# Cross-attention probabilities turned ten blocks a row tile, padding masks added on four row tiles, and new borders of the neighbouring stages

## What was changed

- The probabilities of a row tile are cut at 128 columns: two banks of four blocks of 128, and one bank of two blocks of 104, each the 52 remaining columns of two neighbouring head groups. That is ten transposes instead of 12, and the third copy has half the columns. Values and sum matrices are laid out to match.
- Layer 0's mask is cut into three groups of keys (25, 26, 26). Each row tile has 12 mask matmuls of about 26 rows, on the rows of the score matmul of the same head group, instead of four of 77 rows. The mask arrives in that layout, and ScalarE makes its bfloat16 form in three copies where VectorE made it in one.
- Gated linear attention: the gated output is transposed unnormed and multiplied with a centred `wout` (mean over rows taken off, `ln_w` in it); the factor of each token is applied where the product is added to X. LN_GLA is gone. The work goes by units of two token tiles (u = 0 to 3); units 2 and 3 and their norms and queries run inside the first rounds of layer 0's cross-attention.
- The products of the decays are made in a loop of their own ahead of the scaled keys.
- The table of the sigmoid is loaded earlier; two PSUM copies of each batch go from ScalarE to VectorE; input transfers are ordered anew.
- LN_F0's statistics of batch 1, the key masks, the values of layer 1 and the rows of the last dispatch move to other places; the numbers of filling matmuls (`warm`) change.

```diff
-ROWS = -(-GK // NJ)
-JROWS = [min(ROWS, GK - j * ROWS) for j in range(NJ)]
+REST = GK - 2 * P
+JROWS = [P, P, 2 * REST]
...
+NBLK = 2 * NG + NG // 2
+MKEYS = ((0, 25), (25, 51), (51, KEYS))
+MC = len(MKEYS)
+MN = 26
...
+def block_at(j, k):
+
+    return NG * j + k if j < 2 else 2 * NG + k // 2
+
+
+def mask_at(j, k):
+
+    return 2 * j + k % 2
...
 FILL_START = 16
-FILL_GLA = (10, 3, 4, 3, 4)
-FILL_ROUTING = (6, 4, 6)
+FILL_GLA = (5, 2, 5, 4, 7)
+FILL_ROUTING = (6, 4, 3)
...
+            for b in range(B):
+                pool.wait_ge(s.f_ready, b + 1)
+                for lv in range(1, LEVELS):
+                    if lv > 1:
+                        pool.wait_ge(s.tot_step, totalled(lv - 1, b))
+                    t = total(lv - 1, b).rearrange("p (n two) -> p n two", two=2)
+                    pool.tensor_tensor(total(lv, b), t[:, :, 0], t[:, :, 1], ALU.mult).then_inc(s.tot_step, 1)
             for lv in range(1, LEVELS):
...
+            act.preload_act_table_set("sigmoid_and_others")
...
+            act.activation(wln[:, :], ea("wout"), ACT.Copy, scale=ea("lnw")).then_inc(s.w_ln, 1)
...
+            act.wait_ge(s.masks_in, 48)
+            for c in range(MC):
+                act.copy(maskT0[:, c, :], padmask_sb[:, c * NT * P // 4:(c + 1) * NT * P // 4].bitcast(U8)).then_inc(s.maskT, 1)
...
-            for b in range(B):
-                ln_rstd(LN_GLA, b)
-                ln_out(LN_GLA, b, scale=ea("lnw"))
...
+            def gla_rstd(u):
+
+                act.wait_ge(s.g_moments, u + 1)
+                act.activation(glogvar[:, 2 * u:2 * u + 2], gmoments[:, 2 * u:2 * u + 2, 1], ACT.Ln, bias=tiny[:, 0:1]).then_inc(s.g_logvar, 1)
+                act.wait_ge(s.g_logvar, u + 1)
+                act.activation(grstd[:, 2 * u:2 * u + 2], glogvar[:, 2 * u:2 * u + 2], ACT.Exp, scale=-0.5).then_inc(s.g_rstd, 1)
+
+            def gla_turned(u):
+
+                act.wait_ge(s.og_T, u + 1)
+                act.copy(pair(g1T, u), bank[4][:, 0:2 * P]).then_inc(s.ogT_ready, 1)
+
...
+            def gated(u):
+
+                dve.wait_ge(s.o_ready, u + 1)
+                dve.wait_ge(s.gate_ready, u // 2 + 1)
+                dve.tensor_tensor(pair(og, u), bank[O_BANK[u]][:, 0:2 * P], pair(gate, u), ALU.mult).then_inc(s.og_ready, 1)
+
...
+            def add_gla(u):
+
+                dve.wait_ge(s.p_out, u + 1)
+                dve.wait_ge(s.g_rstd, u + 1)
+                for j in range(2):
+                    t = 2 * u + j
+                    last = dve.scalar_tensor_tensor(out=X[:, t, :], in0=bank[OUT_BANK[u]][:, j * P:(j + 1) * P],
+                                                    scalar=grstd[:, t:t + 1], in1=X[:, t, :], op0=ALU.mult, op1=ALU.add)
+                last.then_inc(s.x_gla, 1)
...
+            for u in range(2):
+                gated(u)
+                gla_moments(u)
             add_gla(0)
-            dve.wait_ge(s.x_gla, 1)
-            ln_moments(LN_X0, 0, X)
+            x0_moments(0)
+            add_gla(1)
             ln_norm(LN_X0, 0, X)
-            add_gla(1)
-            dve.wait_ge(s.x_gla, B)
-            ln_moments(LN_X0, 1, X)
-            ln_norm(LN_X0, 1, X)
+            x0_moments(1)
...
+                        if i == 0:
+                            add_gla(2)
+                            x0_moments(2)
+                            gla_moments(3)
+                        if i == 1:
+                            ln_norm(LN_X0, 1, X)
+                            add_gla(3)
+                            x0_moments(3)
+                        if i == 2:
+                            ln_norm(LN_X0E, 1, X)
+                        if i == 3:
...
-            dve.wait_ge(s.x_res, NPAIR)
-            ln_moments(LN_F0, 1, X)
...
+                            dve.wait_ge(s.x_res, NPAIR)
+                            ln_moments(LN_F0, 1, X)
...
-            for b in range(B):
-                warm(FILL_GLA[b], bank[4])
-                ln(LN_GLA, b)
-                turned(LN_GLA, b)
-                for j in range(TPB):
-                    last = mm(bank[2 * b][:, j * P:(j + 1) * P], tile(nT, b * TPB + j), ea("wout"))
...
+            def gla_turn(u):
+
+                pe.wait_ge(s.level_kept, B * LEVELS)
+                pe.wait_ge(s.og_ready, u + 1)
+                if u:
+                    pe.wait_ge(s.ogT_ready, u)
+                for j in range(2):
+                    last = pe.transpose(bank[4][:, j * P:(j + 1) * P], tile(og, 2 * u + j), ident)
+                last.then_inc(s.og_T, 1)
+
+            def gla_out(u):
+
+                pe.wait_ge(s.ogT_ready, u + 1)
+                pe.wait_ge(s.state_ready, 3 * B)
+                pe.wait_ge(s.w_c, 1)
+                for j in range(2):
+                    last = mm(bank[OUT_BANK[u]][:, j * P:(j + 1) * P], tile(g1T, 2 * u + j), woutc[:, :])
                 last.then_inc(s.p_out, 1)
 
...
-                for k in range(NG):
-                    if l == 0:
-                        last = mm(bank[at + k][:, 0:GK], tile(maskT0, i), hf("maskout", KEYS), start=False)
...
+                    mm(bank[k][:, 0:GK], qT[f, b, t * P:(t + 1) * P], kblk[f, l, b, :], stop=(l == 0))
+                if l == 0:
+                    for c, (lo, hi) in enumerate(MKEYS):
+                        for k in range(NG):
+                            row, n = slice(k * GF, k * GF + hi - lo), hi - lo
+                            last = mm(bank[k][:, 0:GK].rearrange("p (h k) -> p h k", h=GH)[:, :, lo:hi], maskT0[row, c, i * P:(i + 1) * P],
+                                      hf("maskout")[row, :].rearrange("p (h k) -> p h k", h=GH)[:, :, 0:n], start=False, skip_group_check=True)
+                else:
...
-                for k in range(NG):
-                    at = k * GK + j * ROWS
-                    last = pe.transpose(bank[4 + n % 2][0:r, k * P:(k + 1) * P], probs[:, g % 2, at:at + r], ident)
+                for m in range(NG if j < 2 else NG // 2):
+                    k = m if j < 2 else 2 * m
+                    at = k // 2 * 2 * GK + JCOL[j][k % 2]
+                    last = pe.transpose(bank[4 + n % 2][0:r, m * P:(m + 1) * P], probs[:, g % 2, at:at + r], ident)
                 last.then_inc(s.pT, 1)
...
-                    rhs = ptT[n % 2][0:r, NG * j + k, :, :].rearrange("p t q -> p (t q)")
+                    rhs = ptT[n % 2][0:r, block_at(j, k), :, :].rearrange("p t q -> p (t q)")
                     if sums:
-                        m = rowm1[0:r, b, j, :] if l else wk("summask", j * GF, GF)[0:r, :]
+                        m = rowm1[0:r, b, mask_at(j, k), :] if l else wk("summask", mask_at(j, k) * GF, GF)[0:r, :]
...
+            for u in range(2):
+                gla_rows(u)
+            gla_turn(0)
+            gla_rows(2)
+            gla_out(0)
+            gla_turn(1)
+            gla_rows(3)
+            gla_out(1)
+            pe.wait_ge(s.half_in, 16)
+            warm(FILL_GLA[0], bank[7])
             ln(LN_X0, 0)
-            warm(FILL_GLA[3], bank[4])
-            query(0, 0)
-            pe.wait_ge(s.x_gla, B)
-            pe.wait_ge(s.maskT, 1)
-            warm(FILL_GLA[4], bank[4])
-            pe.wait_ge(s.vb_ready, 2 * B)
...
+                    if (l, i) == (0, 2):
+                        pe.wait_ge(s.xq_ready, 2)
+                        warm(FILL_GLA[3], bank[7])
+                    if (l, i) == (0, 3):
+                        turned(LN_X0, 1)
+                        warm(FILL_GLA[4], bank[7])
+                    if i < NT and (l, i) != (1, 1):
+                        scores(l, i)
+
+                    if l == 0:
                         if i == 0:
+                            ln(LN_X0E, 0)
+                            gla_out(2)
+                            query0(1)
+                            gla_turn(3)
+                            warm(FILL_GLA[2], bank[6])
+                        if i == 1:
+                            gla_out(3)
+                        if i == 2:
                             ln(LN_X0, 1)
-                            scores(l, 1)
...
-            dispatch_rows(0, (0, 2))
+            dispatch_rows(0, (0, 3))
             router(1, 1)
             chosen(1)
-            dispatch_rows(0, (2, 3))
+            dispatch_rows(0, (3, TPB))
             slots_of(1)
-            dispatch_rows(0, (3, TPB))
-            dispatch_rows(1, (0, TPB))
```

More of the change, by code:

```diff
@@ L269, in total, with totalled, rows_made @@
             return totals[:, at + b * n:at + (b + 1) * n]
+        def totalled(level, b):
+            return b * (LEVELS - 1) + level
+        def rows_made(b, j, half_):
+            return b * TPB * (1 + half_) + j + 1
         @block.sync
@@ L359, in _ @@
             add_bias(0, 1)
+            pool.wait_ge(s.rowm, 1 + B)
+            for b in range(B):
+                values(1, b)
             pool.wait_ge(s.ffn0_in, 16)
@@ L609, in _, with dispatched @@
             ln_out(LN_X1, 0)
-            query(1, 0)
+            query1(0)
             ln_rstd(LN_ATT, 1)
```

(76 more changed lines are left out.)

300 lines of the change are left out of this document (171 added, 129 removed).

## The program it belongs to

```python
# layer 0
x = x + gla(layernorm(x))       # gated linear attention
x = x + xattn0(ctx, layernorm(x), mask_BxSxS2_bk1)   # 16 heads of 8, 77 keys, mask of each query row
x = x + moe0(layernorm(x))      # 8 experts of 256, gated, top 2
# layer 1
x = x + causal(layernorm(x))    # attention, softmax over the whole matrix
x = x + xattn1(ctx, layernorm(x), mask_Bx1x1xS2_if1) # mask of each key
x = x + moe1(layernorm(x))      # 8 experts of 512, top 2, capacity 80

def gla(x):
    v, q, lg = split(x @ W_in.T)
    q = silu(q); f = sigmoid(lg); k = 1 - f
    # S = f * S + k v^T ;  o = q S   over the 512 tokens
    o = o * sigmoid(x @ W_g1.T @ W_g2.T)
    mu, var = mean(o), variance(o)          # of each token
    return ((o - mu) * rsqrt(var + 1e-5) * ln_w) @ W_out.T

def xattn0(ctx, x, mask):
    q = (x @ Wq + bq) / sqrt(8); k = ctx @ Wk + bk; v = ctx @ Wv + bv
    s = where(mask, -1e18, q k^T)           # of each head: 512 x 77
    return (softmax(s) v) @ Wo + bo
```

## The kernel as it stood

| | before |
|---|---|
| median of three runs | 299.58 us |
| the profiled execution | 299.16 us |
| its span | 296.7 us, 5390 instructions |
| TensorE busy (PE) | 269.8 us, 91% |
| weight loads (PEld) | 208.4 us, 70% |
| VectorE busy (DVE) | 180.2 us, 61% |
| ScalarE busy (ACT) | 138.8 us, 47% |
| GpSimd busy (POOL) | 59.0 us, 20% |
| share of the chain that ended last | PE 67%, DVE 11%, ACT 10%, issue 4%, POOL 4%, DMA 2% |

### One profiled run, no edit

How to read it: one execution, slowest core, us unless ns; L and a number is a source line. 1 busy time by engine, 2 the same in 40 slices (tenths; PEclk the granted TensorE clock), 3 DMA queues, 4 the chain that set the end, 5 groups by cost and what they waited for, 6 DMA issues and landing times.

```text
span 296.7 us, 5390 instructions
## 1 busy us (share of the span) xinstructions
PE 269.8 (91%) x2069; PEld 208.4 (70%) x2074; DVE 180.2 (61%) x503; ACT 138.8 (47%) x259; POOL 59.0 (20%) x75
## 2 busy tenths in 40 slices
PE   7799997868998989999999999888989997999994
PEld 3489984435656667888878988555746565699994
DVE  3437769795568466476663448877758748844322
ACT  2653012348667545353273272547657754244410
POOL 4008983294000100100000000101100013092000
PEclk9999999999999999999999999999999999999999
DMA  7680005500000000000000000940000000000002
GB/s 237 239 347 0 1 2 141 143 3 0 2 0 3 2 0 0 2 0 3 0 0 2 0 0 3 384 182 2 0 2 0 2 2 1 0 2 0 3 0 71
DMA packets 4089, 13.23 MB, mean 45 GB/s; under 512 B 241, under 2 KB 2320, under 8 KB 3680
## 3 DMA queue, kind: packets, MB, share of 16 engines
q1 hardware_dynamic: 2832, 10.43, 9.2%
q0 software_dynamic: 1232, 2.47, 3.0%
HBM read 12.37 MB, written 0.52 MB: 43 GB/s over the span
## 4 chain that ended last, share of the span: by engine, by line
PE 67%; DVE 11%; ACT 10%; issue 4%; POOL 4%; DMA 2%; SPq 0%; DVEq 0%; ACTq 0%; POOLq 0%
PE banks L1052 57%; PE banks L1277 5%; POOL region_a L312 3%; DMA X<-in_x 2%; PE banks L1070 2%; DVE rowmax L916 2%; DVE stats L653 2%; DVE region_c L924 1%; PE banks L1497 1%; ACT region_a L469 1%; ACT nT L408 1%; ACT region_a L497 1%; ACT L578 1%; ACT region_c L510 1%; ACT region_c L469 1%
## 5 line engine op out<-in xcount | busy, mean ns | idle before, releaser
L1052 PE MATMUL banks<-region_a 128*128 128x128 f32 (+3 forms) x316 | 41.7, 281 | 0.9 <-DVE region_a L1037 0.5
L1052 PEld LDWEIGHTS banks<-region_a 128*128 128x128 f32 x316 | 38.8, 191 | 3.7 <-ACT region_a L497 1.0
L578 ACT ACTIVATE region_a<-banks 128x512 f32<-128x512 f32 x32 | 19.0, 597 | 41.8 <-PE banks L1052 41.8
L968 DVE TENSOR_TENSOR region_a<-banks,region_a 128x512 f32<-128x512 f32 x32 | 21.9, 687 | 23.8 <-ACT region_a L578 23.5
L1277 PE MATMUL banks<-early_sb,region_c 128*103 128x128 f32 (+1 forms) x192 | 28.8, 283 | 6.6 <-ACT region_c L469 2.0
L1277 PEld LDWEIGHTS banks<-early_sb,region_c 128*103 128x103 f32 (+1 forms) x192 | 21.9, 155 | 14.7 <-issue 5.4
L1052 PEld LDWEIGHTS banks<-region_b,region_a 128*128 128x128 f32 x256 | 30.9, 192 | 1.8 <-issue 0.5
L1052 PE MATMUL banks<-region_b,region_a 128*128 128x128 f32 x256 | 31.3, 275 | 0.0
L916 DVE TENSOR_REDUCE rowmax<-banks 128x16 f32<-128x1232 f32 x16 | 23.0, 1438 | 10.3 <-PE banks L1052 10.2
L1052 PE MATMUL banks<-xhi,whi 128*128 128x512 f32 x64 | 27.4, 428 | 1.4 <-DVE region_a L968 1.3
L1052 PE MATMUL banks<-xlo,whi 128*128 128x512 f32 x64 | 25.3, 395 | 0.0
(11 more groups left out here) (168 smaller groups left out, 440.2 us busy)
## 6 DMA issues: line engine op xcount, KB each, us to landing
region_e<-in_ffn SPq DMA_DIRECT2D x1, 4096.0 KB, 12.6
region_b<-in_ffn SPq DMA_DIRECT2D x1, 3072.0 KB, 10.2
whi<-in_ffn POOLq DMA_DIRECT2D x1, 2048.0 KB, 8.7
work_sb<-in_work SPq DMA_DIRECT2D x1, 1257.0 KB, 9.4
X<-in_x SPq DMA_DIRECT2D x2, 256.0 KB, 4.7
out<-X SPq DMA_DIRECT2D x2, 256.0 KB, 2.4
early_sb<-in_early SPq DMA_DIRECT2D x1, 448.5 KB, 3.6
region_a<-in_glamask SPq DMA_DIRECT2D x1, 288.0 KB, 7.0
```

The costliest lines, as they stand in the source:

```text
L578: act.activation(gact[:, u % 2, :], bank[2 * (u % 2)][:, :], ACT.Silu).then_inc(s.act, 1)
L968: dve.tensor_tensor(hid[:, i % 2, c, :], bank[2 * (u % 2) + 1][:, :], gact[:, u % 2, :], ALU.mult).then_inc(s.hid, 1)
L1052: return pe.matmul(o, lhsT=l, rhs=r, start=start, stop=stop, **kw)
```

## Timing with the edit

Change in run time: -3.9%.

The changed kernel takes 287.51 us (median of four runs, 286.91 to 288.39) against 299.3 us on the same chip: a ratio of 0.9612, 95% interval 0.9571 to 0.9653. The time is inside the range; the likeliest case, 285.1 us, was 2.4 us too low.

A forecast was written before the change was run, and what follows sets the result against it. Bounds: a serial chain from the linear attention's last level to the first row maximum, and TensorE in steady cross-attention rounds. Terms: 9.5 + 1.5 + 1.0 + 4.5 + 1.2 - 3.2 = 14.5 us, so 285.1 us, range 280.5 to 290.5.

The forecast's parts named there:

- The chain: Last level of linear attention to first row maximum: 20.1 us becomes an estimated 10.5 us, so 9.5 us go.
- The late work: Units 2 and 3 on VectorE between layer 0's first four softmaxes: about 6 us into 4.5 us free, giving back 2.5 us.
- The levels: Scaled-key steps on GpSimd: about nine products of decays, 0.20 us each, leave the chain, 1.5 us.
- The start: The sigmoid's table load of 1.28 us leaves the start; 1.0 us counted, since TensorE is filled up behind it.
- The steady rounds: Both cross-attentions: fewer transposes and cheaper masks give 4.4 us in layer 0, 2.4 in layer 1; 4.5 us after waits.
- The deduction of a third for waits: Steady rounds of both layers: waits on VectorE and ScalarE should take back a third of the gain, leaving 4.5 us.
- The border of the first mixture of experts: Ahead of the first expert: the statistics (0.88 us) and their aggregation leave, 1.2 us.
- The way to end slower: Mask matmuls cost a full instruction each (11 us) and late units cancel the chain's gain: about 301 us; slower 0.03.
- uneven starts elsewhere: Outside the first softmaxes, place not named further: a deduction of 0.7 us from the gain.

## Looking back

### Why the prediction was right, and which of its steps were off

A round is the work on one row tile of a cross-attention, and the chain here is the stretch from the last state update of the linear attention to the first row maximum of layer 0.

**The main cause.** The time fell from 299.3 to 287.5 us, and the span by 11.6 us. The largest part, about half, is that VectorE's additions, statistics and norms of the second batch of the linear attention left the chain ahead of the first row maximum and run between the first softmaxes of layer 0. With this work put back ahead, together with ScalarE's factors and the one output product that feed it and 24 filling matmuls in place of five, the kernel took 292.5 us and 5.7 us more span: 7.05 us more in the chain, 1.40 us less in the rounds. With the transposes and queries of that batch ahead as well, and 36 filling matmuls that held the clock up to layer 1, the kernel took 294.5 us, and the chain was 21.1 us, no shorter than the 20.1 us before the change. Of the rest, ten turns in place of twelve are worth 3.1 us of span and the small masks 1.7 us, by putting each back.

**The chain, forecast to lose 9.5 us, lost 8.7.** From the last state update to the first row maximum it is 11.4 us, where 10.5 were estimated. The prediction named three reasons: a removed norm, units of half the size, and the second half kept behind the first scores. The runs give the last one the weight. Up to the first gated product, 1.96 us went (from 39.59 to 44.87 us before, from 38.78 to 42.10 after), as the key masks and the mask's cast, 1.9 us of VectorE's operations before, no longer stand there. The chain just ahead of the gated product, before and then after:

```profile
43.85 0.68 DVE maskT L745
44.53 0.34 DVE rowm L748 x2
44.87 0.61 DVE region_a L756
```

```profile
42.10 0.43 DVE region_a L857
```

From the first gated product to the first row maximum it was 14.8 us before and 8.1 after, and 15.1 us with VectorE's late work put back ahead. So in that order, without the deferral, the folded norm and the half-size units bring nothing in this place. But VectorE waits 1.98 us there for ScalarE, which serves a query first, and another order could save up to that much; so what the norm and the units bring alone lies between nothing and about 2 us by this run, an estimate. They may also be what makes the deferral possible. Neither was tried alone.

**The late work, forecast to give back 2.5 us, gave back about 3.5.** Layer 0's rounds are 1.1 us longer than before, although the ten turns (1.0 us, by putting twelve back) and the small masks (1.35 us, by putting four of 77 rows back) shorten them: 1.1 + 1.0 + 1.35 = 3.5 us by adding up, if the three do not touch each other. Moved ahead of the first scores, the late work gives back less: 1.40 us with VectorE's part alone, and 2.63 us (31.18 to 28.55) with TensorE's part too, though with 20 filling matmuls in those rounds. The forecast counted VectorE's work alone. TensorE's part, 1.23 us, stands in the rounds of the two late queries: the row maxima of tiles 4 and 5, for one, stand 4.78 us apart after the change and 4.14 us with the queries ahead. No run shows where the last 0.9 us are.

**The levels, forecast to lose 1.5 us, lost nothing. This is the step that failed.** The prediction took the decay products on GpSimd off the chain, because the chain named GpSimd there. Put back between the scaled keys, they left the time at 286.6 us (287.5 without them) and the stretch of the levels at 20.47 us (20.40 without them). A level takes 2.1 us with or without the products, and TensorE's 16 matmuls of a level take 1.9 to 2.1 us of them: in the kernel before, TensorE was busy for 8.39 of the 8.40 us from 30.2 to 38.6 us, while GpSimd was busy for 8.25 (window, length, busy us of PE, PEld, DVE, ACT and POOL, clock, DMA):

```profile
30.20:38.60 8.40, 8.39 (x65) 7.61 (x65) 6.14 (x17) 0.12 (x1) 8.25 (x17) 1.00 0.00 1
```

Two engines were full there, and the chain showed one. After the change TensorE is left as the fuller of the two (7.84 of 8.5 us, GpSimd 6.12), and it most likely keeps the pace; that the products cost nothing is shown by the run, that TensorE is the reason is read from these shares. The stretch is 20.40 us in place of 20.25: up to the last four levels, where TensorE has more matmuls now, it is 11.12 in place of 10.80 us, and from there on 9.28 in place of 9.45.

**The start, forecast at 1.0 us, gave 0.96,** but not by the table load of 1.28 us. That load still ends right before the first sigmoid (9.36 us, then 10.65), and the first projection even starts 1.2 us later (8.96, was 7.79), as its weights land later. What went is above all TensorE's wait of 1.48 us for a copy that ScalarE made behind three sigmoids and another copy, and that VectorE makes now: from the first projection to the matmuls that read the copy it is 4.01 us, and was 6.14. So the number is right by another path, which is luck. This is read from the two traces; no run isolates it, and in the traces of four altered kernels with the same start the levels begin at 17.86 to 18.46 us (18.38 here, 19.34 before), so the gain lies between 0.9 and 1.5 us against the one trace before. On ScalarE and TensorE, before and then after:

```profile
10.04 1.28 ACT L418 ACT_TABLE_LOAD   x1
11.34 0.60 ACT L418 ACTIVATE region_a<-banks 128x512 f32<-128x512 f32 x1
...
13.93 1.16 PE L1052 MATMUL banks<-early_sb,region_a 128*128 128x128 f32 x8 [1.48 <-ACT region_a L425]
```

```profile
9.36 1.28 ACT L465 ACT_TABLE_LOAD   x1
10.65 0.60 ACT L469 ACTIVATE region_a<-banks 128x512 f32<-128x512 f32 x1
...
12.97 1.06 PE L1181 MATMUL banks<-early_sb,region_a 128*128 128x128 f32 x8
```

**The steady rounds, forecast at 4.5 us, gave 4.4** by the two put-backs: 3.1 us for twelve turns instead of ten, and 1.35 us for the masks. (The masks cost another 0.5 us ahead of the first row maximum, which the chain above has already.) The deduction of a third for waits was right in kind: of two neighbouring rounds of layer 1 one gained 0.47 us (4.61 to 4.14) and the other 0.07 (4.30 to 4.23), where TensorE waits for VectorE's heads. The prices of the single steps were read as the length of a record (0.70 us for four mask matmuls, 0.60 us for four transposes), while the next work starts 0.53 us behind the first of the masks and 0.45 us behind the first of the transposes. The Trainium skill, "TensorEngine Tiling (Array Packing)", Key Properties, says that tiles of the array can load weights and multiply in parallel; the trace agrees: 12 mask matmuls of 25 or 26 rows, each about 206 ns in the records, all start within 0.12 us, and the next work starts 0.25 us behind the first of them.

**The border of the first mixture of experts, forecast at 1.2 us, gave 1.05:** from its first matmul to its first output matmul it is 6.41 us, and was 7.46, by the two traces alone. The wait of 1.07 us that TensorE had there for VectorE, behind the statistics, is gone.

**The way to end slower did not come true.** It had 12 small matmuls at 0.17 us each; they cost 0.021 us each (0.25 us for 12). In the sum, 14.5 us were forecast and the span fell by 11.6 us: the levels account for 1.65 us of the miss, the chain for 0.8 us, the late work for 1.0 us and the smaller terms for about 0.3 us; against them, the 0.7 us deducted for uneven starts elsewhere was not seen. The total came closer than its terms, since that deduction made up for part of the levels.

### What to carry to other kernels

Where a stage ends in a serial chain over several units and the next one begins with only the first of them, do just that unit ahead and put the others where the slower engine of the next stage waits: here the same VectorE work took 7.05 us in the chain (1.98 us of it a wait for ScalarE) and 1.40 us in the rounds. Before crediting a removal to the engine that the chain names, look at the busy time of the others in the same window: where two are full, taking work off one may give nothing, as here. A transpose less in a round is worth more than its own time where two banks are turned in alternation (0.43 us by putting two back in a round of layer 1, while four in a row took 0.45 us to the next work before the change), and nearly nothing in a round that waits for another engine (0.04 us).

### What the runs showed of the hardware

- Four row groups of TensorE take small matmuls faster than the duration of one suggests. With 12 of 25 or 26 rows and 100 or 104 columns, about 206 ns each, into four PSUM banks, the next work starts 0.25 us behind the first. With four of 77 rows and 308 columns, the same 1,232 columns in all, it is 0.53 us. The 12 start in sets of four, one on each row group: at 76.849, 76.856, 76.863 and 76.869 us, and the next set from 76.899 us.
- Idle TensorE time can cost twice. With all units of the linear attention ahead of the first scores and nine filling matmuls the engine was busy for 5.6 of the 9 us from 53 to 62 us, with no single gap between matmuls above 0.6 us, and the granted clock was then 0.53 and 0.50 (1.2 GHz in place of 2.4) from 62 to 70 us; with 36 filling matmuls it was busy for 7.4 us in the same window and the clock stayed at 1.00, and the kernel took 294.5 us instead of 297.1. The Trainium skill, "TensorE: Matmul & The Clock Gate", Part 1, has it that the engine's own activity releases the throttle; the two runs agree in this stretch. But not every fall follows such idle time: in the run with nine, the clock was also 0.72 from 38 to 44 us, behind 4 us in which TensorE was busy for 3.63, while the changed kernel was busy for 3.66 of the same 4 us and kept 1.00. What lowered it there stays open.
